# Shared expert tiles: first-layer bias by two fp32 products, gelu in two operations

### What is the reference?

```python
# x_flat: 2048 x 256; sW1: 256 x 1024, sb1: 1024; sW2: 1024 x 256, sb2: 256
logits = x_flat @ gate_w.T
probs = softmax(logits); top_w, sel = top_k(probs, 2)          # 2 of 8 experts
...
sh = gelu(x_flat @ sW1 + sb1, approximate=False)               # the shared expert, all tokens
out = out + sh @ sW2 + sb2                                     # out: weighted sum of the routed experts
```

### Which lines change?

For the shared tiles the bias is taken out of the gelu operation. At the start VectorE divides the bias columns by the scale that the gelu applies, TensorE turns them into eight rows of 128, and VectorE copies the rows out of PSUM. For each shared tile TensorE then writes the bias into the tile's two PSUM banks by two fp32 products (eight rows, 512 columns, the moving operand a repeated piece of the identity), and the hidden products add to it. The gelu of a shared tile is two operations of 512 columns. The routed tiles keep eight gelus of 128 columns with a bias.

```diff
@@ -1837,11 +1838,17 @@
         many = carve(NT)
         iota_i = carve(E, dt=I32)
         iota = carve(E)
+        bias_cols, bias_unit = carve(FC), carve(1)
+        bias_rows = carve(P)
 
         h_ps = inner.enter_context(nc.psum_tensor("moe_h_ps", [P, 2, FC, P], F32))
         y_ps = inner.enter_context(nc.psum_tensor("moe_y_ps", [P, 2, 512], F32))
         x_ps = inner.enter_context(nc.psum_tensor("moe_x_ps", [P, 512], F32))
         small_ps = inner.enter_context(nc.psum_tensor("moe_small_ps", [P, 512], F32))
+
+        def gelus(n):
+
+            return 2 * min(n, NT) + FC * max(n - NT, 0)
 
         def low(n):
             return lows[:, 0, :] if n < NT else table[:, n - NT, :]
@@ -1891,16 +1898,30 @@
                         last = pe.transpose(x_ps[:, c * P:(c + 1) * P], tile_rows[:, j % TILES_IN, c * P:(c + 1) * P], ident[:, :])
                     last.then_inc(ph.x_turned, 1)
 
+                def lay_bias(n, k):
+                    if n == 0 and k == 0:
+                        pe.wait_ge(ph.bias_scaled, 1)
+                        pe.transpose(small_ps[0:FC, 0:P], bias_cols, ident[:, :]).then_inc(ph.bias_turned, 1)
+                        pe.wait_ge(ph.bias_ready, 1)
+                    if n >= 2:
+                        pe.wait_ge(ph.gelu_done, gelus(n - 2) + k + 1)
+                    pe.matmul(h_ps[:, n % 2, 4 * k:4 * k + 4, :], bias_rows[0:FC, :],
+                              ident[0:FC, 4 * k:4 * k + 4].unsqueeze(2).to_broadcast([FC, 4, P]), start=True, stop=True)
+
                 def hidden(n, w1):
 
+                    if n < NT:
+                        lay_bias(n, 0)
+                        lay_bias(n, 1)
                     pe.wait_ge(ph.x2_ready, n + 1)
                     for m in range(FC):
-                        if n >= 2 and m % 4 == 0:
-                            pe.wait_ge(ph.gelu_done, FC * (n - 2) + m + 4)
+                        if n >= NT and m % 4 == 0:
+                            pe.wait_ge(ph.gelu_done, gelus(n - 2) + (m // 4 + 1 if n - 2 < NT else m + 4))
                         for i, (pw, px) in enumerate(((0, 0), (1, 0), (0, 1))):
                             for c in range(DC):
                                 last = pe.matmul(h_ps[:, n % 2, m, :], w1(pw, c * FF + m * P, P), xparts[:, n % 2, px, c, :],
-                                                 start=(i == 0 and c == 0), stop=(i == 2 and c == DC - 1))
+                                                 start=(n >= NT and i == 0 and c == 0), stop=(i == 2 and c == DC - 1),
+                                                 skip_group_check=n < NT)
                         if m % 4 == 3:
                             last.then_inc(ph.hidden_ready, 1)
 
@@ -2019,10 +2040,14 @@
                         if n >= 1:
                             act.wait_ge(ph.h2_ready, 2 * (n - 1) + k + 1)
                         act.wait_ge(ph.hidden_ready, 2 * n + k + 1)
-                        for m in range(4 * k, 4 * k + 4):
-                            act.activation(hf[:, m, :], h_ps[:, n % 2, m, :], ACT.Gelu, bias=low(n)[:, m:m + 1],
+                        if n < NT:
+                            act.activation(hf[:, 4 * k:4 * k + 4, :], h_ps[:, n % 2, 4 * k:4 * k + 4, :], ACT.Gelu,
                                            scale=low(n)[:, FC:FC + 1]).then_inc(ph.gelu_done, 1)
-                        act.wait_ge(ph.gelu_done, FC * n + 4 * k + 4)
+                        else:
+                            for m in range(4 * k, 4 * k + 4):
+                                act.activation(hf[:, m, :], h_ps[:, n % 2, m, :], ACT.Gelu, bias=low(n)[:, m:m + 1],
+                                               scale=low(n)[:, FC:FC + 1]).then_inc(ph.gelu_done, 1)
+                        act.wait_ge(ph.gelu_done, gelus(n) + (k + 1 if n < NT else 4 * k + 4))
                         if n >= 2:
                             act.wait_ge(ph.out_ready, n - 1)
                         act.activation(hparts[n % 2][:, 0, 4 * k:4 * k + 4, :], hf[:, 4 * k:4 * k + 4, :], ACT.Copy,
@@ -2180,6 +2205,11 @@
                 dve.tensor_scalar(xmult[:, :], xmult[:, :], PART_TOP, None, ALU.mult)
                 bounds(0, EARLY).then_inc(ph.scales_ready, 1)
                 dve.wait_ge(ph.scales_ready, 1)
+                step(dve.reciprocal(bias_unit, lows[:, 0, FC:FC + 1]))
+                dve.scalar_tensor_tensor(out=bias_cols, in0=lows[:, 0, 0:FC], scalar=bias_unit, in1=ones[:, 0:FC],
+                                         op0=ALU.mult, op1=ALU.mult).then_inc(ph.bias_scaled, 1)
+                dve.wait_ge(ph.bias_turned, 1)
+                dve.tensor_copy(bias_rows[0:FC, :], small_ps[0:FC, 0:P]).then_inc(ph.bias_ready, 1)
                 second_half(0)
                 for n in range(ALL + 1):
                     if n + 1 < ALL:
```

More of the change, by code:

```diff
@@ L1768, in expert_block @@
          ph.x1_ready, ph.x2_ready, ph.hidden_ready, ph.gelu_done, ph.h1_ready, ph.h2_ready, ph.out_ready,
-         ph.out_taken, ph.tiles_known, ph.product_made, ph.table_ready, ph.first_copied) = ph.semaphores(
+         ph.out_taken, ph.tiles_known, ph.product_made, ph.table_ready, ph.first_copied, ph.bias_scaled, ph.bias_turned,
+         ph.bias_ready) = ph.semaphores(
             "dve_step", "asked", "answered", "made", "gates_ready",
@@ L1773, in expert_block @@
             "x1_ready", "x2_ready", "hidden_ready", "gelu_done", "h1_ready", "h2_ready", "out_ready", "out_taken",
-            "tiles_known", "product_made", "table_ready", "first_copied")
+            "tiles_known", "product_made", "table_ready", "first_copied", "bias_scaled", "bias_turned", "bias_ready")
         in_flight = Phase(nc, ctx, "moe_dma")
```

### What does the profiler show before the change?

The page is one execution under the profiler, slowest core; times in us unless marked ns, Lnnn a source line. Parts: engine busy times, 40 slices in busy tenths (PEclk is TensorE's granted clock), DMA queues, the critical chain, the costliest instruction groups (busy, mean ns, idle before and its releaser), DMA issues. The chain is left out here.

```text
span 3525.4 us, 113165 instructions
## 1 busy us (share of the span) xinstructions
PE 2870.4 (81%) x44720; PEld 1942.9 (55%) x44720; DVE 2365.9 (67%) x9963; ACT 1506.7 (43%) x4195; POOL 661.4 (19%) x394
## 2 busy tenths in 40 slices
PE   7696772777878856789964878999999999999898
PEld 2322441122222214779932434689889889889566
DVE  5524554677777626676656445688888788888787
ACT  3595541356565613778812222433333233333333
POOL 0000000378788920522200000000000000000110
PEclk7798886899999976899977988755555555555899
DMA  2000003111111042111122000000000000000000
GB/s 73 0 1 13 1 1 110 24 20 23 23 22 22 15 151 100 47 53 50 43 78 87 0 0 0 3 5 5 5 5 5 5 5 5 5 5 5 6 9 11
DMA packets 73610, 91.25 MB, mean 26 GB/s; under 512 B 20054, under 2 KB 63787, under 8 KB 72204
## 3 DMA queue, kind: packets, MB, share of 16 engines
q1 hardware_dynamic: 67712, 73.15, 7.0%
q0 software_dynamic: 3408, 9.34, 0.8%
q10 hardware_dynamic: 1988, 1.77, 0.2%
HBM read 54.96 MB, written 16.67 MB: 20 GB/s over the span
## 5 line engine op out<-in xcount | busy, mean ns | idle before, releaser
L2955 PE MATMUL gru_sums<-gru_keep,gru_u 128*128 128x4 f16 x12288 | 471.5, 166 | 2.4 <-DVE gru_keep L3037 0.3
L2955 PEld LDWEIGHTS gru_sums<-gru_keep,gru_u 128*128 128x128 f16 x12288 | 410.9, 104 | 29.4 <-issue 2.5
L1418 DVE TENSOR_REDUCE diff_mx<-diff_m_ps 128x1 f32<-128x512 f32 x512 | 328.6, 683 | 97.7 <-PE diff_m_ps L1261 94.8
L2955 PE MATMUL gru_sums<-gru_hh_parts,gru_u 128*128 128x4 f16 x8192 | 362.3, 166 | 4.1 <-issue 3.3
L1369 ACT ACTIVATE diff_probs<-diff_s_ps 128x512 f32<-128x512 f32 x512 | 278.0, 595 | 153.7 <-PE diff_s_ps L1252 152.4
L2955 PEld LDWEIGHTS gru_sums<-gru_hh_parts,gru_u 128*128 128x128 f16 x8192 | 297.6, 104 | 4.5 <-issue 3.4
L1473 POOL TENSOR_TENSOR diff_sums<-diff_sums,diff_probs 128x2048 f32<-128x2048 f32 x64 | 289.4, 4521 | 18.9 <-ACT diff_probs L1369 15.1
L2993 ACT ACTIVATE gru_r_factors<-gru_sums 128x8 f32<-128x8 f32 x512 | 92.7, 181 | 418.8 <-PE gru_sums L2955 418.8
L3070 POOL COPY stream_b<-gru_h 128x512 f32 x8 | 8.8, 1101 | 1367.3 <-DVE gru_r_parts L3057 1367.3
L2955 PE MATMUL gru_sums<-gru_take_rests,gru_u 128*128 128x4 f16 x4096 | 254.2, 166 | 0.0
L2955 PE MATMUL gru_sums<-gru_r_parts,gru_u 128*128 128x4 f16 x4096 | 191.1, 169 | 33.3 <-DVE gru_r_parts L3033 4.5
(11 more groups left out here) (557 smaller groups left out, 6583.0 us busy)
## 6 DMA issues: line engine op xcount, KB each, us to landing
moe_weights<-in_L_ffn_W SPq DMA_DIRECT2D x16, 1024.0 KB, 12.7
diff_k_twice<-diff_high SPq DMA_DIRECT2D x128, 48.0 KB, 2.2
expert_slots<-diff_blank SPq DMA_DIRECT2D x1, 5031.0 KB, 17.7
stream_a<-expert_slots SPq DMA_DIRECT2D x39, 129.0 KB, 2.1
diff_q_twice<-diff_high SPq DMA_DIRECT2D x256, 16.0 KB, 1.8
moe_weights<-in_L_cond_w_R SPq DMA_DIRECT2D x1, 4096.0 KB, 14.2
moe_both<-expert_pairs SPq DMA_DIRECT2D x4, 1024.0 KB, 9.2
stream_b<-in_x SPq DMA_DIRECT2D x4, 512.0 KB, 8.3
```

The lines of the kernel that those rows point to most:

```text
L1418: dve.tensor_reduce(mx[:, i % 2, kt, at:at + 1], m_ps[:, m % 3, :], X_AXIS, ALU.max).then_inc(ph.maxes_ready, 1)
L2955: last = pe.matmul(sums[:, par, g, m * B:(m + 1) * B], part[:, g, c, m * P:(m + 1) * P], state[:, c * B:(c + 1) * B], start=False, stop=(l ...
```

### What were the times without the change?

| | before |
|---|---|
| time, median of 3 runs | 3531.99 us (3528.89 to 3532.27) |
| the profiled execution | 3527.11 us |
| its span | 3525.4 us |
| TensorE (PE) busy | 2870.4 us, 81% |
| VectorE (DVE) busy | 2365.9 us, 67% |
| ScalarE (ACT) busy | 1506.7 us, 43% |
| GpSimd (POOL) busy | 661.4 us, 19% |
| mean granted TensorE clock | 0.771 |

### What was predicted before the run?

TensorE was taken as the spine of the sixteen shared tiles: about 34 us of bias products, less 12 us vanishing in waits, plus 2 us for turning the bias, gave +24 us. Expected 3556 us, between 3538 and 3580; slower 0.80.

### Faster or slower?

Change in run time: +0.71%.

| | before | after |
|---|---|---|
| time, median | 3530.44 us (4 runs, 3524.88 to 3532.27) | 3556.57 us (4 runs, 3546.57 to 3559.07) |
| ratio after / before | | 1.0071, 95% interval 1.0048 to 1.0095 |
| the profiled execution's span | 3525.4 us | 3544.7 us |
| ScalarE busy | 1506.7 us | 1479.3 us |
| TensorE busy | 2870.4 us | 2902.9 us |

The account below looks back on a forecast made before the run.

Parts of the forecast that it names:

- TensorE's added work: Shared tiles: two bias products per tile, in order ahead of every hidden product, on the engine called the spine; +24 us net.
- The saved ScalarE time: Shared tiles' gelus: 1.50 us falls to 0.72 us, freeing 25 us of ScalarE; only waits behind a gelu shorten.
- The strongest way to the other side: Shared tiles: products fit TensorE's 38 idle us, ScalarE's 25 us shorten the row-copy chain by half; near 3520 us; faster 0.10.
- The price of the products: Bias products of the shared tiles: 1.7 us a tile, 27 us at full clock, about 34 with some tiles at half clock.
- What vanishes in waits: Shared tiles: 12 us of the products vanish in TensorE's waits for input part, routing of tile 1 and second hidden part.
- turning the bias at the start: Start of the kernel, before the shared tiles: turning the bias adds 2 us.
- The clock was named as a risk: Shared tiles: thin products may act on the clock as idleness does, so full-row products behind start at half clock; unsized.

### Why was the prediction right, and where its terms were off?

The measured 3556.57 us lies 0.6 us from the 3556 us foretold. That closeness is luck: the four runs alone spread from 3546.57 to 3559.07 us. The mechanism, more work for the engine that carries the stage, held; the terms of the sum were less exact, and their errors cancelled.

- **The main cause, as foretold: TensorE's added work.** TensorE carries the stage of the shared tiles, and the change puts 32 fp32 products in its queue. They take 38.9 us; TensorE's idle time there fell by only 14.9 us (46.5 to 31.6), and the stage grew by 22.1 us. The products alone, with the narrow gelus, give a ratio of 1.0064; fp16 products that take 11.7 us in their place give 1.0002. Part of this loss is the clock behind the products, which the last point takes up.
- **The saved ScalarE time is worth little: right.** The prediction put the saving at 25 us, and ScalarE's busy time in the stage fell by 24.4. The wide gelu alone, with no bias at all, gave a ratio of 0.9981 (0.9966 to 0.9997), so about a quarter of the saving reaches the end. The strongest way to the other side, that the products hide in idle time while the saving shortens the row copies, failed there: TensorE's waits for the copies only went from 19.0 to 15.5 us, since three of them, 4.0 us each, stand behind the scaling of expert weights.
- **The price of the products was set too low: a step that missed.** The prediction took 1.7 us a tile at full clock and 34 us in all, from nine-row fp32 products elsewhere in the kernel, whose records took 0.80 us at a mean clock of 0.54. Measured: 1.91 us a tile at full clock in twelve tiles, 3.7 us in the four tiles that begin at half clock behind waits of 2.2 to 4.0 us, 38.9 us together. Halving from half to full clock was right (3.7 to 1.91 us); a record at half clock took 0.93 us (3.71/4) and not 0.80. Why it took longer than that of nine rows stays open.
- **What vanishes in waits was also set too low**, 12 us against 14.9 measured, and **turning the bias at the start cost nothing** where 2 us were added: the first bias product begins 3.54 us after the product that spreads the largest values, as the first hidden product did before (3.47 us), since scaling and turning the bias run beside the split of the input. 38.9 - 14.9 is 24.0; the other groups of TensorE's queue make it 22.1.
- **The clock was named as a risk and not put in the sum; the runs show it to be a real part of the loss.** The hidden and output products of the stage took 107.5 us before and 106.1 us after, so a sum that left them as they were came out. But the risk was real: in tile 4 the hidden products behind the bias products of eight rows ran at a clock of 0.61, in 4.48 us. With zero rows added to make the products 128 rows deep, almost as long as before (37.3 us) and with TensorE idle for as long (32.1 us), they ran at 1.00 in 2.84 us; hidden and output products of the stage fell to 96.8 us, the stage by 13.4 us and the ratio to 1.0025 (1.0010 to 1.0039, against 1.0048 to 1.0095 for the change as it stands). So by the stage about 60% of the loss, 13.4 of 22.1 us, hangs on the thinness of the products (the intervals of the ratios leave that share wide), and the time that they hold TensorE makes the other 8.7 us. That the sum held without a term for this is luck too: the prediction gave no reason why the other products should stay as they were.

### What carries over to other kernels?

Work moved from an engine with slack to the one that carries the stage can cost far more than it saves: 25 us saved on ScalarE were worth about 7 us alone (1 to 12 by the interval), and 38.9 us added to TensorE lengthened the stage by 22.1. Price such a product by its records and columns, not by its rows or arithmetic: 32 fp32 products of eight rows by 512 columns took 38.9 us, of 128 rows 37.3. And look at the products behind a thin one, which may run at half clock although the engine was busy all through the thin one; here zero rows up to 128, or a shorter fp16 product, took most of the loss away. Fp16 products padded to 128 rows were not tried.

### What did the runs show of the hardware?

- **Rows and the clock.** Behind 1.9 us of back-to-back products of eight rows, with TensorE busy 1.90 of 1.90 us, the granted clock fell from 1.00 to a mean of 0.61, partly at the lower level of 1.2 GHz; behind products of 128 rows and nearly the same length (1.73 us a tile) it stayed at 1.00, at 2.4 GHz. This was so in tiles 4, 5, 7 and 8, in which TensorE turns token rows ahead of the bias behind a wait for a row copy (0.68 us with eight rows, 0.68 or 1.04 us with 128). The Trainium skill ("TensorE: Matmul & The Clock Gate", Part 1: The HAM clock gate) says that the gate follows how busy the engine has been recently. On these two kernels, with the engine equally busy, the measured clocks differ, so here busy time alone does not decide, and the measurement stands. In tiles 10 to 15, which turn no routed rows, the thin products did not lower the clock (hidden products 2.85 us), so thinness alone was not enough; what else it takes was not tested. Elsewhere in the kernel before, sixteen fp32 records of nine rows kept TensorE busy for 12.75 us, and the clock was 0.92 from 1779 to 1780 us and 0.50 from there to 1790 us.
- **An fp32 product is two records.** The 32 bias products are 64 records in the trace. Each record of 512 columns took 0.48 us in sequence at full clock (1.91 us for four). An fp16 product is one record; the pair of a tile took 0.53 us.
- **The bias operand has a price.** A gelu of 128 columns took 453 ns with a bias and a scale per partition, and 364 ns with the scale alone, 89 ns less. The Trainium skill ("ScalarE: Activation LUTs", What ACT_TABLE_LOAD costs) gives about 93 ns for each such operand; these rows agree.
